# Expert sums of the last layer kept token-major, routing weights transposed four tiles at once

### What does this kernel compute?

```python
t = x * rsqrt(mean(x * x) + EPS) * scale
g = t @ gate_w + gate_b                      # 16 logits for each token
vals, idx = top_k(g, 4)
route = sum(one_hot(idx, 16) * softmax(vals)[..., None], axis=-2)
acc = 0
for w1, b1, w2, b2, r in experts:            # 16 of them
    h = t @ w1 + b1                          # 2 x 128 wide
    s = swiglu(h)                            # min(h_even, 7) * sigmoid(1.702 * ..) * 8
    acc = acc + r[..., None] * (s @ w2 + b2)
x = x + tanh(g_ffn[1]) * (layernorm(x) + acc)   # x + acc is the ffn's output
```

### What was edited?

The down matmul swaps its operands: the weighted activations of a token tile become the stationary side and the expert's weights the moving side, so that one call with 512 moving columns becomes four with 128, and the sum comes out token-major. The copy by ScalarE and the four transposes behind it are gone; VectorE's `last` reads the accumulation bank itself, and stands at step 4 of a group and no longer at step 13. The bias is one matmul with a block-diagonal operand (64 x 512) in place of 16 x 512. For that the routing weights of the four tiles are transposed in one go (128 x 64 to 64 x 128, formerly four transposes of 128 x 16), and their way to DRAM takes four DMAs for one. The transposed z of the next group (`zT`) waits on `last` where it had waited on the copy.

```diff
             def last(f):
-                dve.wait_ge(n_f, f + 1)
+                dve.wait_ge(l_y, f * E1 + (E1 + 2))
                 dve.wait_ge(n_xa, f + 1)
-                v.scalar_tensor_tensor(X[:, tiles(f), :], t3(bank(spare(f + 1))), TG[:, 3:4], X[:, tiles(f), :], ALU.mult,
+                v.scalar_tensor_tensor(X[:, tiles(f), :], t3(bank(4 + f % 2)), TG[:, 3:4], X[:, tiles(f), :], ALU.mult,
                                        ALU.add).then_inc(l_fin, 1)
...
-            def sums(f):
-                act.wait_ge(l_y, f * E1 + (E1 + 2))
-                nc.scalar.activation(AT, bank(4 + f % 2), ACT.Copy).then_inc(n_acce, 1)
...
-                nc.scalar.activation(rtf(r), bank(rbank(r), 1, 0, E1), ACT.Copy).then_inc(n_rte, 1)
+                nc.scalar.activation(rtf(r), bank(rbank(r), 1, 0, G * E1)[:, 0:P], ACT.Copy).then_inc(n_rte, 1)
...
+                        if e == 4 and has_f:
+                            last(f)
...
-                        if e == 13:
-                            if has_a:
-                                stats(slots(a), True, 0)
-                            if has_f:
-                                last(f)
+                        if e == 13 and has_a:
+                            stats(slots(a), True, 0)
...
             def zT(r, p):
                 pe.wait_ge(n_z2, r + 1)
                 if p >= 1:
-                    pe.wait_ge(n_acce, p)
+                    pe.wait_ge(l_fin, p)
...
             def wT(r):
                 pe.wait_ge(n_r, r + 1)
-                for t in range(G):
-                    ins = nc.tensor.transpose(PS[0:E1, rbank(r), t * P:(t + 1) * P],
-                                              t3(gate_flat(r)[1])[:, t, :], ID)
-                ins.then_inc(n_rt, 1)
-
-            def sums(f, p):
-                pe.wait_ge(n_acce, f + 1)
-                pe.wait_ge(n_d, min(p + 2, NGR))
-                for t in range(G):
-                    ins = nc.tensor.transpose(PS[:, spare(p), t * P:(t + 1) * P], AT[:, t * P:(t + 1) * P], ID)
-                ins.then_inc(n_f, 1)
+                nc.tensor.transpose(PS[0:G * E1, rbank(r), 0:P], gate_flat(r)[1], ID).then_inc(n_rt, 1)
...
                     pe.wait_ge(n_rte, g + 1)
+                    pe.wait_ge(n_d, g + 1)
                     if g >= 2:
                         pe.wait_ge(l_fin, g - 1)
-                    mm(bank(4 + g % 2), B2E, rtf(g), start=True, stop=False)
+                    mm(bank(4 + g % 2), rtf(g), B2E, start=True, stop=False)
                 pe.wait_ge(l_sx, k + 3)
-                mm(bank(4 + g % 2), W2E[:, e, :], SX[k % 4], start=False, stop=(e == E1 - 1)).then_inc(l_y, 1)
+                for t in range(G):
+                    ins = mm(PS[:, 4 + g % 2, t * D:(t + 1) * D], SX[k % 4][:, t * P:(t + 1) * P], W2E[:, e, :],
+                             start=False, stop=(e == E1 - 1 and t == G - 1))
+                ins.then_inc(l_y, 1)
...
-                sp.dma_start(rt_d[g], rtf(g)).then_inc(l_rt, 16)
+                for t in range(G):
+                    sp.dma_start(rt_d[g, :, t * P:(t + 1) * P], rtf(g)[t * E1:(t + 1) * E1, :]).then_inc(l_rt, 16)
...
-                    sp.wait_ge(l_rt, 16 * (g + 1))
+                    sp.wait_ge(l_rt, 16 * G * (g + 1))
```

More of the change, by code:

```diff
@@ L185, in build @@
         WVT1, GW1 = LW[:, 64:192], LW[:, 192:208]
[L186 to L189, removed]
+        B2E = LW[0:G * E1, 512:1024]
+        WQK, WQB = LW[:, 208:336], LW[:, 336:337]
+        KROW, KONE = LW[0:NC_CTX, 337:465], LW[0:NC_CTX, 465:466]
+        QKN = AW[0:QK, 3072:3072 + 2 * D + 1 + NC_CTX]
         WQN, WKN, BKN, BQB = QKN[:, 0:D], QKN[:, D:2 * D], QKN[:, 2 * D:2 * D + 1], QKN[:, 2 * D + 1:2 * D + 1 + NC_CTX]
@@ L203, in build @@
         SX = [A1[:, i:i + 512] for i in (3072, 3584, 5120, 5632)]
-        AT = A1[:, 4096:4608]
         RED, CAP = A1[:, 6656:6656 + D], A1[:, 6784:6784 + E1 + 1]
@@ L207, in build @@
         TT, ZB = LB[:, 0:2048], LB[:, 2048:4096]
-        RTF = LB[0:E1, 4096:6144]
+        RTF = LB[0:G * E1, 4096:4096 + GC * P]
         GL, GO = (LB[:, 7168 + 320 * i:7488 + 320 * i].rearrange("p (t e) -> p t e", t=TC) for i in range(2))
@@ L260, in build @@
             "sigmoid", "o"))
-        n_x, n_z2, n_t2, n_t2e, n_g, n_d, n_de, n_r, n_rt, n_rte, n_acce, n_f = (sem("l2r_" + n) for n in (
-            "x", "z", "zT", "zT_out", "gate", "diff", "silu", "weights", "wT", "wT_out", "sum_out", "sumT"))
+        n_x, n_z2, n_t2, n_t2e, n_g, n_d, n_de, n_r, n_rt, n_rte = (sem("l2r_" + n) for n in (
+            "x", "z", "zT", "zT_out", "gate", "diff", "silu", "weights", "wT", "wT_out"))
         block = ctx.enter_context(nc.Block())
@@ L323, in rtf @@
         def rtf(g):
-            return cols(RTF, g) if g else ZB0[0:E1, :]
+            return RTF[:, g % GC * P:(g % GC + 1) * P] if g else ZB0[0:G * E1, 0:P]
         def gate_rows(g):
@@ L349, in weights @@
                 act.wait_ge(n_w, 1)
-                nc.scalar.activation(LW[:, 336:465], bank(7)[:, 0:D + 1], ACT.Copy)
-                nc.scalar.activation(LW[0:NC_CTX, 465:594], bank(7, 1, 0, NC_CTX)[:, D + 1:2 * D + 2],
+                nc.scalar.activation(LW[:, 208:337], bank(7)[:, 0:D + 1], ACT.Copy)
+                nc.scalar.activation(LW[0:NC_CTX, 337:466], bank(7, 1, 0, NC_CTX)[:, D + 1:2 * D + 2],
                                      ACT.Copy).then_inc(n_we, 1)
@@ L443, in stream @@
                             k(a)
-                        if e == 4:
-                            if has_f:
-                                sums(f)
-                            if has_a:
-                                xT(a)
+                        if e == 4 and has_a:
+                            xT(a)
                         if e == 6 and has_r:
@@ L796, in stream @@
                                 gate(r)
[L797 to L801, removed]
+                        if e == 11 and has_a:
+                            out(a)
                         if e == 13 and has_r:
@@ L2101 @@
     con[:, C_SLOT + 1] = 2 * np.arange(P) + 1
+    b2e = np.zeros((G, E1, G, D), np.float32)
+    for g in range(G):
+        b2e[g, :, g] = i["L1_ffn_mlp2_b"]
+    b2e = b2e.reshape(G * E1, G * D)
     arrays = {
@@ L2123 @@
         "w2e": t(i["L1_ffn_mlp2_w"].transpose(2, 0, 1)),
-        "b2e": t(i["L1_ffn_mlp2_b"]),
+        "b2e": b2e,
         "vec": t(np.concatenate([
```

### What did one profiled run look like?

The page is one execution under the profiler, slowest core; times in us unless marked ns, Lnnn a source line. Parts: engine busy times, 40 slices in busy tenths (PEclk is TensorE's granted clock), DMA queues, the critical chain, the costliest instruction groups (busy, mean ns, idle before and its releaser), DMA issues.

```text
span 1162.7 us, 20193 instructions
## 1 busy us (share of the span) xinstructions
PE 1054.4 (91%) x6191; PEld 741.6 (64%) x6191; DVE 859.6 (74%) x2866; ACT 626.0 (54%) x1088; POOL 512.1 (44%) x520
## 2 busy tenths in 40 slices
PE   4999998976899998969999969998989998999998
PEld 3556665653566666659988959998975444444443
DVE  5988887677888886688864435888786998878643
ACT  3546664533456654535544424544527766766775
POOL 0000000000577777007777777777727777770000
PEclk8999999978899999979999989999979999999999
DMA  9999200000011112316656766766654545364331
GB/s 270 316 285 321 112 1 1 1 1 1 32 49 53 53 52 75 81 56 202 222 190 207 225 197 194 219 209 188 208 162 160 203 174 182 120 213 164 134 147 48
DMA packets 105327, 166.49 MB, mean 143 GB/s; under 512 B 13279, under 2 KB 63975, under 8 KB 100585
## 3 DMA queue, kind: packets, MB, share of 16 engines
q1 hardware_dynamic: 88718, 131.67, 34.5%
q0 software_dynamic: 16512, 33.59, 9.9%
HBM read 95.73 MB, written 69.47 MB: 142 GB/s over the span
## 4 chain that ended last, share of the span: by engine, by line
PE 65%; DVE 22%; issue 4%; ACT 4%; POOL 2%; DMA 2%; SPq 0%; POOLq 0%; DVEq 0%; ACTq 0%
PE PS L2004 8%; PE PS L2023 6%; PE PS L744 6%; PE PS L734 5%; PE PS L1848 5%; PE PS L1838 4%; PE PS L1831 4%; PE PS L1815 4%; PE PS L1810 4%; PE PS L1996 3%; PE PS L2013 3%; POOL sb_Y L994 2%; PE PS L1823 2%; PE PS L1908 2%; PE PS L1901 2%
## 5 line engine op out<-in xcount | busy, mean ns | idle before, releaser
L975 POOL DMA_INDIRECT sorted_rows<-sb_XR,sb_POS x256 | 249.8, 976 | 435.9 <-PE PS L1823 297.7
L994 POOL DMA_INDIRECT sb_Y<-sorted_out,sb_POS x256 | 259.9, 1015 | 101.7 <-issue 64.9
L744 PE MATMUL PS<-sb_A,sb_RT 128*128 128x512 f32 x256 | 133.8, 607 | 8.8 <-DVE sb_A L560 8.5
L2004 PE MATMUL PS<-sb_WGU,sb_A 128*128 x768 | 134.0, 318 | 0.0
L1707 DVE TENSOR_TENSOR sb_A<-PS,sb_A 128x512 f32<-128x512 f32 x96 | 66.4, 691 | 75.5 <-PE PS L2023 74.7
L560 DVE SCALAR_TENSOR_TENSOR sb_A<-sb_A,sb_RW 128x512 f32<-128x512 f32 x124 | 85.0, 689 | 46.5 <-ACT sb_A L408 45.7
L2004 PEld LDWEIGHTS PS<-sb_WGU,sb_A 128*128 128x128 f32 x768 | 118.2, 194 | 0.0
L2023 PE MATMUL PS<-sb_RW,sb_A 88*128 x768 | 105.4, 281 | 14.0 <-DVE sb_A L1707 14.0
L734 PE MATMUL PS<-sb_WGU,sb_RT 128*128 128x512 f32 x224 | 116.7, 603 | 0.0
L408 ACT ACTIVATE sb_A<-sb_A 128x512 f32<-128x512 f32 x128 | 91.7, 717 | 41.4 <-DVE sb_A L560 41.2
L2023 PEld LDWEIGHTS PS<-sb_RW,sb_A 88*128 88x128 f32 x768 | 98.9, 196 | 17.5 <-issue 17.5
(11 more groups left out here) (330 smaller groups left out, 1962.3 us busy)
## 6 DMA issues: line engine op xcount, KB each, us to landing
sb_RW<-routing SPq DMA_DIRECT2D x31, 1024.0 KB, 6.9
sorted_rows<-sb_RT SPq DMA_DIRECT2D x2, 12288.0 KB, 78.7
sb_A<-sorted_rows SPq DMA_DIRECT2D x96, 256.0 KB
sorted_out<-sb_A SPq DMA_DIRECT2D x96, 256.0 KB
sb_WGU<-in_wgu SPq DMA_DIRECT2D x1, 5664.0 KB, 60.9
sorted_rows<-sb_XR,sb_POS POOLq DMA_INDIRECT x256
sb_Y<-sorted_out,sb_POS POOLq DMA_INDIRECT x256
sb_RW<-in_wd SPq DMA_DIRECT2D x1, 2816.0 KB
```

Of the source, the lines that this page charges most:

```text
L744: mm(bank(4 + g % 2), W2E[:, e, :], SX[k % 4], start=False, stop=(e == E1 - 1)).then_inc(l_y, 1)
L975: pool.indirect_dma_start(out=xs[c], in_=XR[:, t, :], in_offset=None, out_offset=bass.IndirectOffsetOnAxis(ap=POS[:, b * TOPK + k:b * TOPK ...
L994: pool.indirect_dma_start(out=GBUF[r][:, k * D:(k + 1) * D], out_offset=None, in_=ys[c], in_offset=bass.IndirectOffsetOnAxis(ap=POS[:, b * ...
L2004: ins = mm(gu_bank[i % 2][:, t, 0:1 + 2 * EI], EXT[i % 2][:, t * P:(t + 1) * P], WGU[:, e[t], :], start=True, stop=True)
```

### What were the times without the change?

| | before |
|---|---|
| time, median of 3 runs | 1162.38 us (1162.28 to 1166.75) |
| the profiled execution: its time, its span | 1164.56 us, 1162.7 us |
| TensorE matmul busy | 1054.4 us, 91% |
| VectorE busy | 859.6 us, 74% |
| ScalarE busy | 626.0 us, 54% |
| GpSimd busy | 512.1 us, 44% |
| granted TensorE clock, mean | 0.959 |
| down matmuls (L744), instructions and mean | 256, 607 ns |
| TensorE busy, 1050 to 1100 us | 47.40 of 50 us |

### What was expected?

The prediction took TensorE to bound the streamed layer, so its terms count nearly one to one: 4.5 - 3.1 - 2.6 - 1.4 = -2.6 us. It forecast 1160 us, range 1154 to 1167 us.

### Faster or slower?

The edit hardly moved the run time (-0.25%).

| | before | after |
|---|---|---|
| time, median beside each other on one chip | 1162.38 us (19 runs) | 1160.15 us (1156.95 to 1163.07, 19 runs) |
| ratio to before, 95% interval | | 0.9975 [0.9965, 0.9985] |
| the same on a second chip | 1165.2 us (20 runs) | 1161.51 us (7 runs), ratio 0.9969 [0.9957, 0.9981] |
| span of the profiled execution | 1162.7 us | 1158.4 us |
| TensorE matmul busy | 1054.4 us | 1050.1 us |

The kernel is faster by 0.25% by the ratio, which is 2.9 us; the two medians differ by 2.2 us. In these two profiles all of the difference lies in the streamed layer, whose first up matmul starts at 869.37 us before and at 869.45 us after. That alone would prove little: among the profiles of this case, whose kernels do nearly the same work ahead of that layer, this start lies between 868.99 and 877.43 us.

The account below looks back on a forecast made before the run.

Parts of the forecast that it names:

- a sum of -2.6 us: Whole kernel: 4.5 us for split down calls, less 3.1 and 2.6 for transposes and 1.4 at the end.
- What the change puts on or takes off TensorE counts nearly one to one: Streamed layer: TensorE is busy 47.40 of 50 us, its down matmul waits for VectorE only 8.5 us, in 10 waits.
- A down call split in four costs 0.035 us: Streamed layer's down matmul: four calls of 128 columns add 0.035 us for each of 128 units, 4.5 us.
- The worry that a stationary side of 128 partitions loads more slowly: Split down matmuls: wide stationary loads might cost 0.085 us a unit, 10.9 us in all in place of 4.5.
- the slower pace of 0.94 us for eight: Instructions with 128 stationary partitions: sixteen take 1.88 us, 0.94 for eight, which the prediction read as partly a wait.
- Transposes off TensorE: Four transposes behind each of seven groups save 3.1 us; three of four routing transposes in eight groups save 2.6 us.
- The four DMAs for one: Routing weights' way to DRAM: issue time on a queue with a few us of slack, expected not to show.
- 1.4 us at the end: Very end of the kernel: removing the copy and the transposes, from 1158.16 to about 1159.5 us, saves 1.4 us.
- ScalarE's saved work: ScalarE loses about 0.9 us of work in a group, which may take a little off the 8.5 us of waits.
- About three units between the residual add and the transposes that wait for it: VectorE's earlier residual add has about three units until the transposes that wait for it, so it should not show.
- the strongest way to slower: Slow wide stationary loads, 10.9 us, plus the residual add stalling TensorE about 0.5 us in each of seven groups: 1170 us.

Follow-up runs that it names:

- The routing part alone: Kernel before with one routing transpose for four, four DMAs for one, and the bias as four matmuls behind the first down: 1162.82 for 1165.09 us, ratio 0.9982.

### Why was the prediction right?

The changed kernel takes 1160.15 us for 1162.38, a ratio of 0.9975 [0.9965, 0.9985], and 0.9969 [0.9957, 0.9981] on a second chip: 2.9 and 3.6 us less by the ratios. Forecast were 1160 us, from a sum of -2.6 us. **The main cause: the change takes slightly more time from TensorE's chain (transposes, and a copy at the end that it waited for) than it gives it (a down matmul split in four).** This is shown for the last three of the eight groups, beside which GpSimd no longer gathers rows for VectorE to add, and in which TensorE waits for nothing but that copy. From the sixth group's bias to the end it was 93.6 us (1069.13 to 1162.7) and is 91.9 (1066.48 to 1158.4), 1.7 us less. The forecast's terms give the same there: -0.21 us for each of the sixth and seventh groups (measured 33.13 to 32.92 and 30.93 to 30.71) and -1.28 for the last. The other 0.9 us of the forecast's sum falls in the five groups beside the gather and ahead of them, where single profiles of one kernel scatter by more than that.

1. *What the change puts on or takes off TensorE counts nearly one to one, since TensorE waits for VectorE's product only 8.5 us.* Right in the last three groups. **Beside the gather this premise does not hold.** There VectorE waits for gathered rows (8.8 us in the kernel before), TensorE waits for VectorE (all its waits come to 11.8 us before and 9.5 after), and time put on TensorE can take the place of a wait. With each down matmul in pieces of 64 columns, 107.5 us more on TensorE, the kernel took 1264.39 us, 99 us (93 to 103 by the interval) more than the kernel before on its chip, where the sum gives 105, and TensorE's waits were gone. So it is in part luck that the whole change came out at the sum: its effect on TensorE in those five groups is small, and so is what their waits could hide.

2. *A down call split in four costs 0.035 us, from 0.89 us less two passes of 0.4275.* Right in size, though no row shows the 0.4275: at the end of the stream five down calls in a row took 4.31 us before (the row below, from its chain of waits) and take 4.48 now, 0.034 us each, 4.4 us over 128 calls.

```profile
1153.83 4.31 PE PS L744 x10
```

   The worry that a stationary side of 128 partitions loads more slowly than the 88 of the expert stage was unfounded; the slower pace of 0.94 us for eight, read in the attention stage, was not seen here. The Trainium skill, "TensorE: Matmul & The Clock Gate", section "LDWEIGHTS (loading the stationary operand)", says that a weight load's time goes by its columns and not by its partitions; 0.89 us with 88 and with 128 partitions agrees. The split is cheap only while a piece has enough moving columns: with the pieces halved to 64 columns a call takes 1.73 us, 0.108 us for each of its sixteen instructions, while the eight of 128 columns take 0.89 us, 0.111 each. The same section's P/1.2 ns gives an estimate of 107 ns for a load of 128 columns, close to that floor of 0.108 us.

3. *Transposes off TensorE: 3.1 us of sums, 2.6 us of routing weights.* Right in size in the last groups. The routing part alone, put into the kernel before, gave 0.9982 [0.9967, 0.9996], 2.1 us where TensorE's terms give 2.4, and 0.33 and 0.30 us less in the sixth and seventh group where they give 0.295. The four DMAs for one cost one wait of 1.1 to 1.7 us on VectorE, at the head of the last group, and none on TensorE.

4. *1.4 us at the end.* Right: from the last down matmul to the start of the residual add it was 1.34 us (1158.16 to 1159.50), and is 0.03 us now.

5. *ScalarE's saved work may take a little off the waits.* Nothing of it can be measured: TensorE's waits for VectorE's product were 8.5 us, and are 7.9 and 8.2 in two profiles. The copy made twice in the kernel before gave 1.0003 [0.9981, 1.0024].

6. *About three units between the residual add and the transposes that wait for it.* **This step was wrong**, though the outcome was as forecast. Counting steps of the program gives some 5 us (three units of about 1.75 us); the trace shows 0.14, 1.05 and 0.36 us between the add's end and the transposes' start in the first three groups with an add, and 0.14 us is what it takes when the transposes do wait. In a second profile of the same kernel they waited 0.3 us, in one group. With the add placed two steps later those transposes waited 13.1 us and the kernel took 1172.68 us, 11.2 more than with the change as made. So the place of the add is what keeps the change from being slower; the stall that was named as part of the strongest way to slower was nearly there.

**What stays open.** The token-major sum without the routing part should have been 2.5 us slower than before by TensorE's terms, since its bank had to be opened by a matmul of zeros. It measured 0.9975 [0.9963, 0.9987] and, repeated, 0.9997 [0.9982, 1.0012]. In the sixth and seventh group its periods were longer by 0.36 us, as the terms say, so the difference lies in the groups with the gather, or ahead of the layer, where times of one kernel scatter by 2 us and more. TensorE's waits in the layer are lower there (9.2 and 8.2 us, for 9.5 and 11.6 in the changed kernel and 10.2 to 13.7 in the kernels with feature-major sums), which fits added work taking the place of waits and does not prove it. An earlier start of the routing transfers in the kernel before (0.9991 [0.9973, 1.0009]) and the copy made twice did not show a cause. That the change came out at the sum is therefore shown for the groups that TensorE alone sets, and only consistent with it for the rest.

**What the experiments point to.** The bias matmul contracted over 64 partitions between neighbours with 128 costs 0.4 us a group: it takes 1.05 us and the next down 1.09. Padded with zeros to 128 partitions both take 0.86 and 0.89, and the changed kernel becomes 0.9956 [0.9937, 0.9975] and, repeated, 0.9955 [0.9938, 0.9971] of the kernel before, the lowest ratios here, though their intervals overlap that of the change itself. In the kernel before, padding from 16 to 128 gives 0.9974 [0.9951, 0.9998], by its middle as much as the whole change.

### What carries over to other kernels?

When one engine bounds a stage, price a rearrangement there by the chain's own durations; but the sum counts one to one only where that engine does not wait, so list its waits group by group first. Read the slack of every newly moved wait from the starts in the trace: counted in program steps it was 5 us, in the trace it was none in one group. Swapping a matmul's operands to save a transpose was nearly free with 128 moving columns to each stationary tile in float32 (0.89 us for 0.86) and cost twice the time with 64 (1.73 us). And a matmul over 16 or 64 partitions was not cheaper here than its neighbours over 128: padding it with zeros gave the faster form.

### What did the runs show of the hardware?

- Between matmuls over 128 partitions, one over 16 or 64 costs about 0.2 us for itself and 0.2 us for the next (1.05 and 1.06 to 1.09 us for 0.86 and 0.86 to 0.89). The Trainium skill, "TensorEngine Tiling (Array Packing)", section "Key Properties", says that a change of the tiling mode drains TensorE; the padded kernels, in which the extra time is gone, agree if such a matmul counts as a change of mode, which no run here shows. The matmuls over 77 or 88 partitions in this kernel show no such step: eight over 88 take 0.89 us.
- Float32 matmuls that each load a stationary tile of 128 columns have a floor of 0.108 us an instruction with 64 moving columns (sixteen in 1.73 us) and take 0.111 us with 128 (eight in 0.89 us).
- TensorE's granted clock fell from 1.00 to 0.50 (2.4 to 1.2 GHz) from 1026.4 to 1033.0 us in the changed kernel, soon after TensorE had waited 1.86 us for VectorE.
